# A decoder layer: three experts of the first batch with the second layer as fp32r products, another order of experts in the second batch, and earlier splits on GpSimd

## The diff under test

Experts 5, 6 and 7 of the first batch take the split form too, so the split experts are n = 5 to 13. The second batch takes its experts in the order 2 to 7, 0, 1, so that the split forms need the parts of six experts' second-layer weights in all (`PARTS`), and its last two, which stay plain, are experts 0 and 1. There are two running totals, one for each batch: GpSimd adds each term to its own, TensorE turns the first one ahead of n = 10 and VectorE adds it behind n = 11's subtractions. The router rows of both batches go to DRAM and are broadcast in three transfers (`WIDE`) of three, five and one rows. GpSimd splits the last three experts' weights right behind the attention, before the root of the layer norm, where it did so behind the second batch's sigmoids. On VectorE the subtractions for n = 5, 6 and 7 are placed between the second batch's context rows, layer norm and router.

The diff, cut to its core:

```diff
...
     BIASED = 1
+    FIRST_SPLIT = 5
...
-    SPLIT = range(E, NE - 2)
+    PLAIN = 2
+    SPLIT = range(FIRST_SPLIT, NE - PLAIN)
     SCALE = float(N) ** -0.5
...
         w2lo_first = sb("w2lo_first", [P, NW, HC, D], F32R)
-        w2hi = sb("w2hi", [P, len(SPLIT), HC, D], F32R)
+        w2hi = sb("w2hi", [P, E - PLAIN, HC, D], F32R)
         w1hi = sb("w1hi", [P, E, HID], F32R)
...
-        def w2_rest(m):
-            return w2lo_first[:, m] if m < 3 else w2lo[:, m - 3]
-        rows = nc.dram_tensor("rows", [E, S], F32, kind="Internal").ap()
+        def expert(n):
+            return n if n < E else (n - E + PLAIN) % E
+        EARLY = E - FIRST_SPLIT
+        PARTS = [*range(FIRST_SPLIT, E), *range(PLAIN, FIRST_SPLIT)]
+        def w2_rest(j):
+            return w2lo_first[:, j] if j < 3 else w2lo[:, j - 3]
+        def terms_added(m):
+            return max(m - 1, 0) if m <= EARLY else m - 2
+        rows = nc.dram_tensor("rows", [B * E, S], F32, kind="Internal").ap()
         wide = probsT[:, :, :, :].rearrange("p n t s -> p (n t) s")
         term = sb("term", [P, 2, S])
-        total = sb("total", [P, S])
+        total = sb("total", [P, B, S])
...
+        def split_bank(n):
+            return bank_expert[n % 2] if n < E else bank_split[(n - E) % 3]
...
-        SUMS = [QT * (E - 1), QT * (NE - len(SPLIT) - 1)]
+        SUMS = QT * (FIRST_SPLIT + PLAIN - 1)
+        WIDE = [(0, FIRST_SPLIT, EARLY, 0, 0), (1, PLAIN, E - EARLY, EARLY, 0),
+                (1, PLAIN + E - EARLY, EARLY - PLAIN, 0, EARLY - PLAIN)]
...
                 sp.dma_start(w2[:, e], W2[e].rearrange("(c p) d -> p c d", p=P)).then_inc(ld_w2[e], 16)
-            sp.wait_ge(wgtT_ready, B)
-            sp.dma_start(rows[:, :], wgtT[:, S:T]).then_inc(gathered, 16)
-            sp.wait_ge(gathered, 16)
-            for m, count in ((0, 1), (1, 2), (3, 3)):
-                e = SPLIT[m] - E
-                sp.dma_start(wide[:, e:e + count], rows[e:e + count].partition_broadcast(P)).then_inc(wide_ready[m], 16)
+            def gather(b):
+                sp.wait_ge(wgtT_ready, b + 1)
+                sp.dma_start(rows[b * E:(b + 1) * E], wgtT[:, b * S:(b + 1) * S]).then_inc(gathered, 16)
+                sp.wait_ge(gathered, 16 * (b + 1))
+            def widen(k):
+                b, e, count, at, taken = WIDE[k]
+                if taken:
+                    sp.wait_ge(term_ready, taken)
+                sp.dma_start(wide[:, at:at + count], rows[b * E + e:b * E + e + count].partition_broadcast(P))\
+                    .then_inc(wide_ready[k], 16)
+            gather(0)
+            widen(0)
+            gather(1)
+            widen(1)
+            widen(2)
             for t in range(TT):
-                sp.wait_ge(summed, SUMS[t // QT] + t % QT + 1)
+                if t < QT:
+                    sp.wait_ge(total_added, 1)
+                else:
+                    sp.wait_ge(summed, SUMS + t % QT + 1)
                 sp.dma_start(out_t[:, t], xr[:, t]).then_inc(stored, 16)
...
-            def split_second(m):
-                e = SPLIT[m] - E
+            def split_second(j):
+                e = PARTS[j]
                 pool.wait_ge(ld_w2[e], 16)
-                if m == 3:
+                if j == 3:
                     pool.wait_ge(proj_psum, STEPS)
                     pool.wait_ge(v_psum, len(VPIECES))
-                nc.gpsimd.tensor_copy(w2hi[:, m], w2[:, e]).then_inc(w2hi_ready, 1)
-                pool.wait_ge(w2hi_ready, m + 1)
-                nc.gpsimd.tensor_tensor(w2_rest(m), w2[:, e], w2hi[:, m].bitcast(F32), ALU.subtract).then_inc(w2lo_ready, 1)
+                nc.gpsimd.tensor_copy(w2hi[:, j], w2[:, e]).then_inc(w2hi_ready, 1)
+                pool.wait_ge(w2hi_ready, j + 1)
+                nc.gpsimd.tensor_tensor(w2_rest(j), w2[:, e], w2hi[:, j].bitcast(F32), ALU.subtract).then_inc(w2lo_ready, 1)
             def round_hidden(n, half):
...
             def add_term(n):
-                m = SPLIT.index(n)
+                m, b = SPLIT.index(n), n // E
                 pool.wait_ge(term_ready, m + 1)
-                if m > 1:
-                    pool.wait_ge(term_added, m - 1)
-                else:
-                    pool.wait_ge(term_ready, 1)
-                nc.gpsimd.tensor_tensor(total[:, :], total[:, :], term[:, m % 2], ALU.add).then_inc(term_added, 1)
+                if terms_added(m) and m != EARLY + 1:
+                    pool.wait_ge(term_added, terms_added(m))
+                nc.gpsimd.tensor_tensor(total[:, b], total[:, b], term[:, m % 2], ALU.add).then_inc(term_added, 1)
             def scale_and_offset():
...
                     sigmoid(1)
+            for j in range(3, len(PARTS)):
+                split_second(j)
             root(4)
...
             sigmoid(3)
-            for m in range(3, len(SPLIT)):
-                split_second(m)
+            round_hidden(5, 0)
+            round_hidden(5, 1)
+            round_hidden(6, 0)
             root(5)
-            for n in SPLIT[0:4]:
+            round_hidden(6, 1)
+            for n in SPLIT[2:]:
                 round_hidden(n, 0)
                 round_hidden(n, 1)
-            for n in SPLIT[1:]:
-                if n + 3 in SPLIT:
-                    round_hidden(n + 3, 0)
-                    round_hidden(n + 3, 1)
+                if n in (E + 1, E + 2, E + 4, E + 5):
+                    add_term(n - 3)
+            for n in SPLIT[-3:]:
                 add_term(n)
...
                 for i in range(2):
-                    c = 2 * (p % (2 * E)) + i
+                    c = HC * expert(p // 2) + 2 * (p % 2) + i
                     last = nc.scalar.activation(hid[:, p % NHID, i], bank_hidden[p % 4][:, i * S:(i + 1) * S], ACT.Gelu,
...
             def hidden(p):
-                b, e = p // (2 * E), p // 2 % E
+                b, e = p // (2 * E), expert(p // 2)
                 if p % (2 * E) == 0:
...
             def expert_out_split(n):
-                m = SPLIT.index(n)
-                pe.wait_ge(w2lo_ready, m + 1)
-                if m < 2:
+                m, j = SPLIT.index(n), PARTS.index(expert(n))
+                pe.wait_ge(w2lo_ready, j + 1)
+                if n < FIRST_SPLIT + 2:
                     pe.wait_ge(summed, QT * (n - 1))
-                elif m == 2:
+                elif n < E + 2:
+                    pe.wait_ge(term_ready, m - 1)
+                elif n == E + 2:
                     pe.wait_ge(x2_ready, B)
...
                     k = (2 * m + c // 2) % 4
-                    dst = bank_split[m % 3][:, 0:S]
-                    nc.tensor.matmul(dst, w2hi[:, m, c], hid_hi[:, k, c % 2], start=(c == 0), stop=False)
-                    nc.tensor.matmul(dst, w2hi[:, m, c], hid_lo[:, k, c % 2], start=False, stop=False)
-                    last = nc.tensor.matmul(dst, w2_rest(m)[:, c], hid_hi[:, k, c % 2], start=False, stop=(c == HC - 1))
+                    dst = split_bank(n)[:, 0:S]
+                    nc.tensor.matmul(dst, w2hi[:, j, c], hid_hi[:, k, c % 2], start=(c == 0), stop=False)
+                    nc.tensor.matmul(dst, w2hi[:, j, c], hid_lo[:, k, c % 2], start=False, stop=False)
+                    last = nc.tensor.matmul(dst, w2_rest(j)[:, c], hid_hi[:, k, c % 2], start=False, stop=(c == HC - 1))
                 last.then_inc(eo_psum, 1)
-            def turn_total():
-                pe.wait_ge(term_added, len(SPLIT) - 1)
+            def turn_total(b):
+                pe.wait_ge(term_added, terms_added(len(SPLIT) if b else EARLY))
                 pe.wait_ge(bias_ready, B)
+                if b:
+                    pe.wait_ge(total_added, 1)
                 for g in range(QT):
-                    last = nc.tensor.transpose(bank_x[:, g * P:(g + 1) * P], total[:, g * P:(g + 1) * P], ident[:, :])
+                    last = nc.tensor.transpose(bank_x[:, g * P:(g + 1) * P], total[:, b, g * P:(g + 1) * P], ident[:, :])
                 last.then_inc(total_turned, 1)
             def expert_out(n):
-                b, e = n // E, n % E
+                b, e = n // E, expert(n)
                 pe.wait_ge(h_ready, 2 * n + 2)
...
                     pe.wait_ge(summed, QT * (n - 1))
+                elif n == SPLIT[-1] + 1:
+                    pe.wait_ge(term_ready, len(SPLIT) - 2)
                 else:
-                    pe.wait_ge(term_ready, 4 if n == SPLIT[-1] + 1 else len(SPLIT))
+                    pe.wait_ge(term_ready, len(SPLIT))
                 if n == NE - 1:
...
                     similarity(3)
+                if n == E + 2:
+                    turn_total(0)
                 if n == NE - 1:
-                    turn_total()
+                    turn_total(1)
                 if n in SPLIT:
...
             def weight_split(n):
-                m = SPLIT.index(n)
+                m, b = SPLIT.index(n), n // E
+                first = m in (0, EARLY)
                 dve.wait_ge(eo_psum, n + 1)
-                if m in wide_ready:
```

(61 more changed lines are left out.)

## The computation

```python
x = x + attention(layernorm(x))           # 16 heads of 64, x is (2, 256, 128)
x = x + cross(layernorm(x), ctx)          # argmax assignment to 512 context rows
xf = layernorm(x).reshape(-1, 128)
logits = xf @ Wr + br                     # 8 experts
topv, _ = lax.top_k(logits, 2)
masked = where(logits >= topv[:, 1:2], logits, -inf)
weights = softmax(masked, axis=-1)
h = gelu(einsum('td,edh->eth', xf, W1) + b1[:, None, :])      # 128 -> 512
expert_out = einsum('eth,ehd->etd', h, W2) + b2[:, None, :]   # 512 -> 128
x = x + einsum('etd,te->td', expert_out, weights)             # all in fp32
```

## Where the time went without the edit

| quantity | value |
|---|---|
| time, median of 3 runs (lowest to highest) | 157.78 us (157.62 to 158.03) |
| time of the profiled execution | 157.74 us |
| span of the profiled execution | 155.8 us |
| TensorE matmul busy | 150.7 us (97%) |
| VectorE busy | 97.1 us (62%) |
| ScalarE busy | 87.3 us (56%) |
| GpSimd busy | 87.2 us (56%) |
| share of the chain that ended last: TensorE, VectorE, ScalarE, GpSimd | 86%, 3%, 3%, 3% |

### Profiler output for the unedited kernel

How to read it: one execution, slowest core, us unless ns; L and a number is a source line. 1 busy time by engine, 2 the same in 40 slices (tenths; PEclk the granted TensorE clock), 3 DMA queues, 4 the chain that set the end, 5 groups by cost and what they waited for, 6 DMA issues and landing times.

```text
span 155.8 us, 3259 instructions
## 1 busy us (share of the span) xinstructions
PE 150.7 (97%) x1105; PEld 122.4 (79%) x1105; DVE 97.1 (62%) x269; ACT 87.3 (56%) x246; POOL 87.2 (56%) x141
## 2 busy tenths in 40 slices
PE   6899999999999999999999999999999999999993
PEld 6656666666777876566678878969999999999993
DVE  0567667676674287879885553846645666656913
ACT  3016776655776176498835828469662355446540
POOL 1436978777879946478835500103798105636740
DMA  5999422099000000000000000000000000250001
GB/s 122 232 264 343 123 72 67 9 288 295 24 0 0 4 0 0 0 0 4 2 0 0 4 0 2 0 4 0 0 4 0 0 0 4 64 173 6 0 0 34
DMA packets 15951, 8.36 MB, mean 54 GB/s; under 512 B 7312, under 2 KB 14656, under 8 KB 15936
## 3 DMA queue, kind: packets, MB, share of 16 engines
q1 hardware_dynamic: 15664, 8.04, 19.3%
q10 hardware_dynamic: 272, 0.13, 0.3%
HBM read 7.89 MB, written 0.27 MB: 52 GB/s over the span
## 4 chain that ended last, share of the span: by engine, by line
PE 86%; DVE 3%; ACT 3%; POOL 3%; DMA 2%; issue 1%; ACTq 0%; POOLq 0%
PE bank L832 12%; PE bank L665 9%; PE bank L636 9%; PE bank L651 9%; PE bank L624 7%; PE bank L784 5%; PE bank L786 5%; PE bank L785 5%; PE bank L606 5%; PE bank L681 4%; PE bank L707 2%; PE bank L730 2%; PE bank L740 2%; PE bank L803 2%; PE bank L805 2%; PE bank L804 2%
## 5 line engine op out<-in xcount | busy, mean ns | idle before, releaser
L331 POOL TENSOR_SCALAR probs<-probs,rden 128x256 f32<-128x256 f32 x64 | 29.7, 478 | 21.6 <-DVE rden L992 21.6
L471 ACT ACTIVATE probs<-bank,nmax 128x256 f32<-128x256 f32 x64 | 29.8, 475 | 20.8 <-DVE nmax L987 20.8
L521 ACT ACTIVATE hid<-bank,b1s 128x256 f32<-128x256 f32 x64 | 25.2, 476 | 17.0 <-PE bank L786 17.0
L987 DVE TENSOR_REDUCE nmax<-bank 128x2 f32<-128x512 f32 x32 | 20.5, 683 | 9.2 <-PE bank L636 9.2
L479 ACT ACTIVATE probsT<-bank 128x512 f32<-128x512 f32 x32 | 19.1, 597 | 10.6 <-PE bank L651 10.5
L651 PEld LDWEIGHTS bank<-ident,probs 128*128 128x128 f32 x128 | 14.5, 142 | 7.7 <-issue 5.9
L651 PE MATMUL bank<-ident,probs 128*128 128x128 f32 x128 | 20.1, 280 | 0.2
L832 PE MATMUL bank<-w,hid 128*128 128x128 f32 x160 | 19.6, 275 | 0.0
L832 PEld LDWEIGHTS bank<-w,hid 128*128 128x128 f32 x160 | 18.7, 192 | 0.5 <-issue 0.5
L784 PE MATMUL bank<-xThi,w1hi 128*128 128x256 f32 x64 | 19.1, 299 | 0.0
L636 PE MATMUL bank<-qk 64*128 64x256 f32 x128 | 18.2, 402 | 0.0
(11 more groups left out here) (114 smaller groups left out, 276.7 us busy)
## 6 DMA issues: line engine op xcount, KB each, us to landing
w1raw<-L_ffn_W SPq DMA_DIRECT2D x8, 256.0 KB, 3.7
w<-L_ffn_W SPq DMA_DIRECT2D x8, 256.0 KB, 5.2
wqkv<-L_attn_w_qkv SPq DMA_DIRECT2D x4, 256.0 KB, 4.6
wqkv<-L_attn_w_qkv SPq DMA_DIRECT2D x4, 128.0 KB, 3.5
ctx_sb<-ctx SPq DMA_DIRECT2D x1, 512.0 KB, 4.9
wo<-L_attn_w_o SPq DMA_DIRECT2D x1, 512.0 KB, 6.1
probsT<-rows SPq DMA_DIRECT2D x1, 384.0 KB, 4.3
probsT<-rows SPq DMA_DIRECT2D x1, 256.0 KB, 3.8
```

What stands on the lines that cost most here:

```text
L331: last = nc.gpsimd.tensor_scalar(probs[:, u % NP, t], probs[:, u % NP, t], rden[:, u, t:t + 1], 1.0, ALU.mult, ALU.mult)
L471: last = nc.scalar.activation(probs[:, u % NP, t], bank_scores[u % NS][:, t * S:(t + 1) * S], ACT.Exp, bias=nmax[:, u, t:t + 1], accum_out ...
L521: last = nc.scalar.activation(hid[:, p % NHID, i], bank_hidden[p % 4][:, i * S:(i + 1) * S], ACT.Gelu, bias=b1s[:, c:c + 1])
L987: nc.vector.tensor_reduce(nmax[:, u], bank_scores[u % NS].rearrange("p (t s) -> p t s", s=S), AX_X, ALU.max, negate=True).then_inc(max_rea ...
```

## Forecast, written ahead of the run

TensorE was taken to bound the kernel where the change acts: 1.08 us saved less 0.22 leaves 0.86, less 0.35 of waits gives about 0.5 us faster, 157.3 us; range 156.6 to 158.0 in 8 of 10 cases.

## On the chip

New time over old: 1.0072, so slower.

The kernel after the change took 158.95 us (median of 4 runs, 158.78 to 159.12); the kernel before, beside it, 157.89 us. The ratio is 1.0072, with a 95% interval of 1.0057 to 1.0087: slower by 1.06 us, where 0.5 us faster had been forecast. The profiled execution took 158.78 us, with a span of 157.0 us.

What follows compares the result with a forecast made beforehand.

Steps and rivals of the forecast that it cites:

- TensorE's stream sets the time here: From 121 to 128 us TensorE's matmuls are busy 7.00 of 7.00 us, so its instruction stream's length and few waits count.
- Three experts in the split form save 1.08 us: On TensorE, three experts' second layers each take 1.42 us instead of 1.78: 3 x 0.36 = 1.08 us off.
- The second turn of a total adds 0.22 us: On TensorE, the second pair of transposes, for the new running total, adds 0.22 us.
- GpSimd's earlier splits fit: The earlier weight splits fit in the 9.07 us that GpSimd waits ahead of the root at 98.92 us.
- About 0.25 us of wait ahead of the layer norm's transposes, because that chain does not shorten: At the second batch's last layer norm, TensorE arrives 0.36 us sooner and waits about 0.25 us for VectorE's rows.
- About 0.1 us of waits from the later router: Four more subtractions for experts 6 and 7 delay VectorE's router and ScalarE's tanh: an estimated 0.1 us of waits.
- strongest way to the other side: Second batch's late router holds expert 8's gelus and the weights' broadcast; TensorE waits over 1.5 us, 158.4 us; slower overall: 0.18.
- the weights' broadcast: Second batch's router weights, five rows in one transfer, held by the late router; part of the over 1.5 us TensorE wait.

## Looking back

### Why the prediction was wrong

The main cause of the measured 1.06 us is the place of one small step. In VectorE's order the second batch's router shift (bias added, largest logit subtracted) stands behind the subtractions for n = 7, so it starts at 127.98 us where it started at 125.21 before. ScalarE's tanh waits for it until 128.66 us, the gelus of n = 8 wait behind the tanh, and TensorE, which then waits inside n = 8, loses 0.90 us there. With the shift alone put ahead of those two subtractions the kernel took 157.92 us, and the path, which is the time from VectorE's add of the cross attention to its last instruction, lost 0.93 us (33.67 to 32.74 us), more than the whole 0.89 us by which the change had lengthened it (from 32.78 us).

The delay does not act alone. In the changed kernel GpSimd's second rounding for n = 8 runs beside VectorE's first subtraction and takes 1.14 us instead of 0.61, as it did before the change (1.08 us). The second subtraction now runs beside the next rounding as well and takes 1.08 us instead of 0.69. With the shift put first neither overlap is there: the two roundings took 1.35 us together and the two subtractions 1.29. No run separates the delay from this overlap; the one move removed both.

Point by point:

- *TensorE's stream sets the time here.* Right. Each move that took a wait out of it shortened the path by as much: 0.38 us at the transposes gave 0.42 us at the end of the path, 0.90 us at n = 8 gave 0.93.
- *Three experts in the split form save 1.08 us.* Right as a size where it can be read: from the layer norm's transposes to the turn of the router weights the path fell from 7.80 to 7.13 us, 0.67 us for experts 6 and 7 (0.72 forecast). Expert 5's 0.36 us stand ahead of the transposes and were lost to the wait there.
- *The second turn of a total adds 0.22 us.* Right: from TensorE's products with the biases, just behind n = 8, to the last VectorE instruction 18.88 us became 19.13, 0.25 us.
- *GpSimd's earlier splits fit.* Right: 3.12 us of its idle time ahead of the root are left.
- *About 0.25 us of wait ahead of the layer norm's transposes, because that chain does not shorten.* The place of the wait was right, its size wrong: it cost 0.77 us, expert 5's 0.36 us and 0.41 us by which the transposes came later than before. The chain did not keep its length. The root took 1.09 us instead of 0.72 beside VectorE's subtraction for n = 6, and the two rows 0.86 us instead of 0.61 beside GpSimd's rounding. With that subtraction moved behind the rows the root took 0.72 us again, and the kernel 158.62 us; with both orders changed and the rounding held back as well, the rows took 0.60 us. The Trainium skill, SBUF — State Buffer, "Who interferes with whom", says that a VectorE instruction with two inputs in SBUF contends with a GpSimd one that reads SBUF; by its section "Summary: rules for kernel authors" the second to start is blocked until the first is done. By that the root, 0.51 us into which the subtraction still ran, would have taken 0.51 + 0.72 = 1.23 us (an estimate); the trace shows 1.09, so the direction agrees and the full length of the block does not.
- *About 0.1 us of waits from the later router.* This is the step that failed most. It cost 0.90 us: the products with the biases, behind n = 8, start 14.54 us after the cross attention's add, and 13.64 us after it with the shift put first. The forecast had this chain in hand as its strongest way to the other side, at over 1.5 us and 158.4 us, but gave it no place in the sum, and its 0.1 us came from no row. The rows needed were in the trace of before. For n = 8 the last subtraction there ended 1.86 us behind the last gelu (131.24 and 129.38 us). The gelus of n = 7 ended at 125.97 us, so the shift could not start before about 127.8 us and the gelus behind the tanh not before about 128.7 us, since shift and tanh took 0.9 us (125.21 to 126.12 us). These are estimates. The gelus of n = 8 started at 127.81 us before the change. The other half of that way, the weights' broadcast, cost TensorE nothing: from 104 us to the end its only two waits are those at the transposes and at n = 8.

Sum on the path: 0.67 gained by experts 6 and 7, against 0.41 net at the transposes, 0.90 at n = 8 and 0.25 for the second turn, 0.89 us longer. The forecast had it 0.51 us shorter; of the 1.40 us between them 0.80 are the router's term and 0.52 that of the wait at the transposes.

The rest up to 1.06 us is not explained. Behind VectorE's last instruction the two traces of the kernel before have 2.30 and 2.32 us, and every trace of a changed kernel 2.51 us or more (2.91 and 2.59 in the two of the change as it stands). Ahead of the cross attention's add, traces differ by tenths as well (120.72 and 120.60 us before, 120.42 and 120.52 after, up to 121.01 in the other changed kernels). Putting two waits elsewhere on VectorE in the change as it stands left the path at 33.64 us, the end at 2.88 and the time at 158.91 us.

With both orders mended the path is 0.39 us shorter than before the change, where TensorE's instructions alone were forecast to take 0.86 us less: the transposes still come 0.04 us later than before, so the wait there eats the 0.36 us of expert 5. The kernel took 157.67 us, equal to before (0.9994, 0.9979 to 1.0009). With the two waits put elsewhere as well it took 157.63 us, 0.2% below the 158.03 us of the kernel before beside it (0.9968 to 0.9996).

### What to carry to other kernels

When work is added to an engine with idle time, ask first what now stands behind it in that engine's order, and then what stands behind that in the next engine's order: a 0.2 us tanh that waited 2.47 us held every gelu behind it here. Put the step that starts such a chain first and the bulk behind it. On VectorE and GpSimd, look also at what the other one runs at that moment, since the small steps of a serial chain were lengthened here by a bulk instruction beside them (a root from 0.72 to 1.09 us), and bulk instructions by each other; but a wait added to keep them apart can cost more than the overlap, as holding one rounding back did (158.38 against 157.67 us).

### What the runs showed of the hardware that wasn't expected

- A root over 128x2 elements on GpSimd took 1.09 us beside a subtraction over 128x512 on VectorE and 0.72 us without it; two normalisations of 128x128 on VectorE took 0.86 us beside a rounding of 128x512 on GpSimd and 0.60 us without it.
- A rounding and a subtraction over 128x512, one on GpSimd and one on VectorE, lengthened each other as well: 1.14 us for the rounding beside a subtraction (0.61 alone), 1.08 us for the subtraction beside a rounding (0.69 alone).
- The kernel before shows what looks like the same effect: the scaling of the context rows by the reciprocal counts (two inputs in SBUF) took 0.79 and 0.90 us beside GpSimd's weight splits, and 0.42 us each after the change, when the splits were gone from there. This made room for a subtraction ahead of the cross attention, for which TensorE does not wait.
- With two more waits ahead of it, for things long done, a VectorE instruction started 0.22 us behind the one before it, where 0.05 us was usual. With these waits put ahead of an add that idles almost 3 us for TensorE, the pause was gone and the add came 0.18 us later (2.98 instead of 2.80 us of idle time). Why waits that are already met cost this much is not shown.
